# Pacing the gathers of the last two groups by the landing of the third gather ahead

### What does this kernel compute?

```python
def _L0_gnn_ref(x, adjacency, W, b):
    a_hat = adjacency + jnp.eye(adjacency.shape[0], dtype=adjacency.dtype)
    dinv = jnp.sum(a_hat, axis=1) ** (-0.5)
    a_norm = dinv[:, None] * a_hat * dinv[None, :]
    support = x @ W.T + b
    return a_norm @ support
x = _layernorm(x + _L0_gnn_ref(x, adj, L0_gnn_W, L0_gnn_b), axis=-1)
```

### What was edited?

In groups 13 and 14 each gather is issued only after the third gather before it has landed, and so is the last gather into `t_store`. The power of group g-1 stands between the third and the fourth gather of group g there. Ahead of group 13 GpSimd does the power of group 10, passes the branch of the extra groups, which it passed behind the gathers of group 13 before, and does the power of group 11. Groups up to 12 are as they were.

```diff
+PACED = GROUPS - 2
+LEAD = 3
...
                 for h in range(H):
+                    if g >= PACED:
+                        pool.wait_ge(*a_landed(*divmod(g * H + h - LEAD, H)))
+                        if h == H - 1:
+                            root(g - 1)
                     old = load_no(g, h) - RING
...
                 if g == GROUPS - 1:
                     pool.wait_ge(over_zeroed, 1)
+                    pool.wait_ge(*a_landed(*divmod(GROUPS * H - LEAD, H)))
                     nc.gpsimd.indirect_dma_start(
                         out=t_store[:, OVER_AT], out_offset=None, in_=own_t,
...
             for g in range(GROUPS):
+                if g == PACED:
+                    root(PACED - 3)
+                    extra_groups(pool, extra_group)
+                    root(PACED - 2)
                 gather(g)
-                if g >= 3:
+                if 3 <= g < PACED:
                     root(g - 3)
-                if g == EXTRA_AT + 3:
-                    extra_groups(pool, extra_group)
-            for g in range(GROUPS - 3, GROUPS):
-                root(g)
+            root(GROUPS - 1)
```

### Where does the old version spend its time?

How to read it: one execution, slowest core, us unless ns; L and a number is a source line. 1 busy time by engine, 2 the same in 40 slices (tenths; PEclk the granted TensorE clock), 3 DMA queues, 4 the chain that set the end, 5 groups by cost and what they waited for, 6 DMA issues and landing times.

```text
span 281.8 us, 3425 instructions; the slowest of 8 cores (275.5 to 281.8 us)
## 1 busy us (share of the span) xinstructions
PE 146.7 (52%) x880; PEld 97.4 (35%) x880; DVE 154.4 (55%) x299; ACT 137.4 (49%) x262; POOL 81.7 (29%) x102
## 2 busy tenths in 40 slices
PE   0055554727358355553565573866677505157770
PEld 0011111112113111142465472865567305046570
DVE  0314444748283857559697457564546653456441
ACT  0765737466483665415633516156544734445531
POOL 8000000000000065155634253354544761440012
PEclk9999976557757955575786768657977755655976
DMA  6999999999999999999999999999999999999502
GB/s 166 305 313 353 347 340 335 343 348 335 337 338 334 343 332 334 346 339 337 336 346 336 341 327 336 325 341 339 339 333 331 320 342 353 332 339 341 201 1 76
DMA packets 13848, 88.47 MB, mean 314 GB/s; under 512 B 2891, under 2 KB 2891, under 8 KB 3332
## 3 DMA queue, kind: packets, MB, share of 16 engines
q0 software_dynamic: 8784, 53.46, 56.0%
q1 hardware_dynamic: 5040, 34.74, 36.8%
HBM read 98.63 MB, written 0.52 MB: 352 GB/s over the span
## 4 chain that ended last, share of the span: by engine, by line
DMA 53%; PE 21%; issue 13%; ACT 4%; DVE 3%; POOL 3%; POOLq 1%; SPq 1%; DVEq 0%; ACTq 0%
DMA ring<-own_t 29%; DMA ring<-rest,row_at 18%; PE ps_out L940 16%; DMA t_store<-own_t,row_at 7%; PE ps_out L888 4%; ACT ring L482 2%; POOL dinv L428 1%; ACT junk L472 1%; DVE parts L687 1%; POOL ring L415 1%; DVE support L704 1%; SPq L340 1%; POOLq L75 0%; POOL rstd L463 0%; PE ps_rank L914 0%
## 5 line engine op out<-in xcount | busy, mean ns | idle before, releaser
L415 POOL DMA_INDIRECT ring<-rest,row_at x60 | 61.7, 1029 | 167.5 <-DVE row_at L543 93.4
L472 ACT ACTIVATE junk<-ring 128x1024 bf16<-128x1024 f32 x56 | 58.7, 1048 | 41.7 <-DMA ring<-own_t 41.6
L482 ACT ACTIVATE ring<-ring 128x1088 f32<-128x1088 f32 x60 | 66.1, 1104 | 24.0 <-DMA ring<-rest,row_at 23.9
L687 DVE TENSOR_REDUCE parts<-ring 128x1 f32<-128x960 f32 x60 | 67.8, 1147 | 15.6 <-DMA ring<-rest,row_at 9.6
L940 PE MATMUL ps_out<-support,t_store 128*128 128x128 f32 x224 | 45.8, 388 | 28.7 <-DVE support L704 28.7
L940 PEld LDWEIGHTS ps_out<-support,t_store 128*128 128x128 f32 x224 | 43.1, 295 | 30.4 <-issue 30.4
L888 PE MATMUL ps_out<-ring,hot 128*32 128x512 f32 x224 | 48.0, 1002 | 0.1
L489 ACT COPY x_t<-ps_turn 128x128 f32<-128x128 f32 x15 | 3.9, 261 | 60.7 <-PE ps_turn L948 60.7
L868 PE MATMUL ps_rank<-marks,before 128*128 128x4 bf16 x14 | 2.3, 164 | 47.2 <-DVE marks L518 47.2
L518 DVE TENSOR_SCALAR marks<-col_abs 128x4 bf16<-128x4 f32 x14 | 2.5, 175 | 42.8 <-ACT junk L472 42.8
L868 PEld LDWEIGHTS ps_rank<-marks,before 128*128 128x128 bf16 x14 | 1.4, 102 | 63.5 <-issue 63.5
(11 more groups left out here) (121 smaller groups left out, 135.2 us busy)
## 6 DMA issues: line engine op xcount, KB each, us to landing
ring<-own_t SPq DMA_DIRECT2D x28, 1024.0 KB, 30.2
own_block<-own_cols SPq DMA_DIRECT2D x4, 1024.0 KB, 33.6
ring<-rest,row_at POOLq DMA_INDIRECT x60, 16.6
base_w_bias<-consts SPq DMA_DIRECT2D x1, 640.0 KB, 18.9
out<-base_w_bias SPq DMA_DIRECT2D x2, 256.0 KB, 2.0
t_store<-own_t,row_at POOLq DMA_INDIRECT x1, 20.3
```

The costliest lines, as they stand in the source:

```text
L415: nc.gpsimd.indirect_dma_start(out=a_load(g, h), out_offset=None, in_=rest[h], in_offset=bass.IndirectOffsetOnAxis(ap=row_at[:, g:g + 1], ...
L472: nc.scalar.activation(junk[:, k % 2], c_tile(k), ACT.Abs, accum_out=col_abs[:, k:k + 1])\
L482: nc.scalar.activation(share, share, ACT.Copy, accum_out=parts[:, g, H + h:H + h + 1])\
L687: nc.vector.tensor_reduce(parts[:, g, h:h + 1], a_part(g, h)[:, 0:V_COLS], AX_X, ALU.add)\
```

### How long did it take before?

| | before |
|---|---|
| time, median of 3 runs | 283.23 us (283.12 to 283.49) |
| time of the profiled execution | 283.48 us |
| its span on the slowest core | 281.8 us |
| spans of the 8 cores | 275.5 to 281.8 us |
| VectorE, PE, ScalarE, GpSimd busy | 55%, 52%, 49%, 29% |
| indirect (software) DMA queue: moved, share of the engines' span | 53.46 MB, 56.0% |
| direct DMA queue: moved, share of the engines' span | 34.74 MB, 36.8% |
| gathers into the ring: count, median from issue to landing | 60, 16.6 us |

### What was predicted before the run?

The prediction took the DMA engines to bound the kernel: 4 to 6 us of new idle time against 4 to 5 us of slack, the worst core deciding, likeliest 2 us later: 283.2 + 2.0 = 285.2 us, range 282.4 to 288.2.

### Did it help?

New time over old: 1.0163, so slower.

| | before | after |
|---|---|---|
| time, median of 6 runs | 283.47 us (283.12 to 284.25) | 287.87 us (286.27 to 289.01) |
| ratio to before, 95% interval | | 1.0163 (1.014 to 1.0186) |
| profiled execution, span of its slowest core | 281.8 us (core 5) | 286.0 us (core 0) |
| mean DMA rate of the 8 cores, 240 to 258 us | 336 GB/s | 267 GB/s |

The account below looks back on a forecast made before the run.

Parts of the forecast that it names:

- The direction, and what bounds the kernel: The DMA engines bound the kernel, loaded with gathers to the end; the change takes their queue away; slower at 0.70.
- When the first gather of group 13 goes out: On GpSimd, behind the power of group 11, whose degrees come at 244.91 us: about 245.6 us, not 226.67.
- The length of the hole: Ahead of group 13 most DMA engines run dry at 245 to 246 us, the slowest at 249.7; leaders lose 2 to 3 us.
- A cost of the pacing of 2 to 3 us: With three gathers in flight, engines may not run ahead of the slowest; each pays for the fullest: 2 to 3 us.
- The slack of 4 to 5 us of the leading DMA engines: At the end most engines finish near 264.5 us, about one at 268.6; this 4 to 5 us lead offsets new idle time.
- Nothing comes back elsewhere: No time is regained outside the DMA stream: PE does not wait last for the powers of groups 11 to 13.
- the 13 us behind the last landings are a fixed chain: From the last landings at about 268.6 us to the end, 13 us that the change leaves alone.
- 4 to 6 us of idle time: New DMA idle time from running dry ahead of group 13 and from the pacing, together 4 to 6 us.
- the worst of eight cores: The end is set by the worst of eight cores; with it the last landing comes 0 to 4 us later, likeliest 2.

### Why was the prediction wrong in size?

The forecast was 285.2 us, 2.0 us slower; the change cost 4.4 us (283.47 to 287.87 us), inside the range of 282.4 to 288.2 us but 2.2 times what was forecast. The main cause: GpSimd waits before it issues the first gather of group 13, and meanwhile the DMA queue runs empty. On the slowest core of the changed kernel the 16 DMA engines stood still for a sum of 5.8 us of mean idle time between 240 and 249 us, in a kernel that these engines bound. With that hold alone, and no wait for a landing anywhere, the kernel took 287.53 us (ratio 1.017). With the same order on GpSimd but the hold cut short by 4.8 us, through VectorE passing its branch behind the degrees of group 11, the ratio was 1.0009.

- **The direction, and what bounds the kernel: right.** The end follows the last landing. On core 0 the store gather landed at about 274.1 us, and the chain that ended last starts from it.
- **When the first gather of group 13 goes out: right.** Forecast was 245.6 us; the four cores read had 244.13 to 245.70 us. The degrees of group 11 are late because VectorE stands some 6 us at the branch of the extra groups.
- **The length of the hole: too short.** I forecast that most DMA engines would run dry at 245 to 246 us and lose 2 to 3 us. I had taken the last landing of group 12 in the kernel before, 249.7 us, and gone back by the lead of the other engines. The lead was about right (the mean engine of core 0 was dry 4.9 us ahead of that landing), the landing wasn't: with nothing queued behind, the same gather landed 3.5 us sooner on that core (246.25 us) and 1.6 us sooner on core 0 (248.80 to 247.24 us). That fits a landing delayed by the full queue behind it, which no run isolates. On core 0 the engines began to run dry at 240 us, the mean one was dry at 242.3 us, and they lost 5.8 us. The time from issue to data, about 2.7 us (245.33 to 248 us), was as estimated; the time of running dry was not.
- **A cost of the pacing of 2 to 3 us: not there as a term of its own.** Taking the landing waits out left 287.51 us (ratio 1.0158 against 1.0163 with them). A lead of 8 with the power of group 11 moved back cost nothing (283.58 us, 1.0009). The landing waits with a lead of three and without the power ahead of group 13 cost 1.2% (1.0118), mostly by a hole of their own in the same place.
- **The slack of 4 to 5 us of the leading DMA engines: over-sized, and the step that made the total miss.** I set the whole lead of the other engines against the new idle time, as if the last one would then end together with them. Adding up the shares by the microsecond from 263 us on, the mean engine of core 0 ended at 265.2 us before and 271.2 us after; the last landing came 3.8 us and 2.9 us behind that. On core 5 the distance went from 3.9 to 2.7 us. So about 1 us of the slack absorbed idle time, not 4 to 5.
- **Nothing comes back elsewhere, and the 13 us behind the last landings are a fixed chain: not quite.** The moved powers cost or gave nothing that the runs show. But on core 5 the stretch from the last landing to the end shrank from 13.2 to 11.8 us: its last 24 matmuls took 3.12 us at a granted clock of 1.00, where before they had taken 4.56 us, most of it at 0.50. The last landing of core 0 came about 5 us later (269.0 to 274.1 us), its span 4.5 us (281.5 to 286.0 us): before, PE was behind by then, with matmuls queued from a stretch at the clock of 0.50, and after it was waiting for the landing.

The sum was 4 to 6 us of idle time minus 4 to 5 us of slack. That gives -1 to 2 us; the forecast of 0 to 4, likeliest 2, was reached by pointing at the worst of eight cores, which had no price of its own. The idle time was near what was measured by luck, through two errors that offset each other: the hole too short, and the pacing a term that isn't there. With the slack at the 1 us that the traces show, the same idle time gives 3 to 5 us, around the 4.4 us measured.

Why GpSimd and VectorE need 6 us for a branch they fall past isn't tested here. The page "Runtime: NRT & Kernel Launch" of the Trainium skill (section "Instruction fetch mechanics") says that a taken branch to a target outside the loaded window stalls until it is fetched by DMA. The trace fits that with 6.07 us of idle VectorE before (core 5), and 6.45 us after the branch was moved (core 1), but no run separates the fetch from other causes.

### What carries over to other kernels?

In a DMA-bound stretch, a wait on the issuing engine is free only while queued work outlasts it, and for the engine that runs dry first, not for the last landing: read the DMA share by the microsecond, and count about 2.7 us from the start of the issue to the first data. When a landing paces new work, choose the lead so that the engines which are ahead still hold a gather when the slowest one finishes its own; here 3 was too few, and 8, with the power moved back too, was enough. If an instruction stands between two issues, look at what its operand waits for: in the kernel with that hold and no landing waits, moving one branch on VectorE took the loss away.

### What did the runs show of the hardware?

Behind the hole the engines are full again but mostly move less: 276 to 306 GB/s at shares of 0.93 to 1.00 on core 1 from 252 to 261 us with the hold alone, and 270 to 281 GB/s on core 0 of the change in the same time, against 327 to 352 GB/s on core 0 before. It lasts some 9 us, and a queue of several waiting gathers doesn't prevent it. On core 0 of the change it is worth about 1.5 us (353, 270, 281 and 280 GB/s from 249 to 261 us against 336, 343, 327 and 352). Together with the 5.8 us of the hole that makes 7.3 us; the mean engine ended only 6.0 us later, and this core had less left to move from 240 us on (8.2 MB against 8.6 MB, summed over the windows).

The lower rate isn't tied to the hole alone. The mean from 252 to 261 us, over the six cores whose stream lasts that long in every kernel, was 345 GB/s before, 303 with the change, 304 with the hold alone, 327 with the hold shortened and 336 with a lead of 8. Core 3 of the change had 339 GB/s behind a hole of 3.7 us, and core 1 with the shortened hold had 307 GB/s without a hole. Its cause stays open.
